# Selection matrices of a graph layer: two wide VectorE operations per group in place of one operation per edge tile

**Trace summary.** How to read it: one execution, slowest core, us unless ns; L and a number is a source line. 1 busy time by engine, 2 the same in 40 slices (tenths; PEclk the granted TensorE clock), 3 DMA queues, 4 the chain that set the end, 5 groups by cost and what they waited for, 6 DMA issues and landing times.

```text
span 2222.3 us, 47831 instructions
## 1 busy us (share of the span) xinstructions
PE 1888.7 (85%) x13211; PEld 1775.1 (80%) x13211; DVE 1244.2 (56%) x5840; ACT 620.1 (28%) x2088; POOL 1593.0 (72%) x1671
## 2 busy tenths in 40 slices
PE   0198988988998998898898888889889898898897
PEld 0098888888887888888888888888888888788887
DVE  7535555655556555565555655555555555555654
ACT  6502222222222222222222222222222222222223
POOL 0477777777777777777777777777777777777771
PEclk9999899888889889888888998988888889988888
DMA  9644444444444444444444444444444444444441
GB/s 358 241 115 120 126 125 119 126 122 123 125 118 125 119 125 125 119 125 118 125 125 118 125 119 126 125 118 125 119 126 125 118 125 119 125 126 118 125 119 46
DMA packets 126843, 287.47 MB, mean 129 GB/s; under 512 B 31808, under 2 KB 69568, under 8 KB 126688
## 3 DMA queue, kind: packets, MB, share of 16 engines
q0 software_dynamic: 79728, 217.82, 34.3%
q1 hardware_dynamic: 45072, 56.48, 7.8%
q10 hardware_dynamic: 2016, 12.85, 1.4%
HBM read 261.33 MB, written 25.69 MB: 129 GB/s over the span
## 4 chain that ended last, share of the span: by engine, by line
POOL 64%; issue 23%; PE 7%; ACT 2%; DVE 2%; POOLq 1%; DMA 1%; ACTq 0%; DVEq 0%
POOL rows L273 64%; PE p_agg L394 4%; ACT agg L339 2%; POOLq L230 1%; PE p_C L521 1%; DVE agg L936 0%; DMA rows<-xn,idx 0%; PE p_B L515 0%; PE p_A L666 0%; PE p_F L440 0%; PE p_E L563 0%; DVE sel L386 0%; PE p_A L663 0%; ACTq L343 0%; DVE cst L312 0%
## 5 line engine op out<-in xcount | busy, mean ns | idle before, releaser
L273 POOL DMA_INDIRECT rows<-xn,idx x1661 | 1590.7, 958 | 584.5 <-issue 501.4
L394 PEld LDWEIGHTS p_agg<-sel,rows 128*128 128x128 f32 x6644 | 870.2, 213 | 259.8 <-issue 116.6
L394 PE MATMUL p_agg<-sel,rows 128*128 128x64 f32 x6644 | 895.4, 298 | 209.6 <-DMA rows<-xn,idx 99.9
L386 DVE TENSOR_SCALAR sel<-iota_f,relc,wc 128x64 f32<-128x64 f32 x1661 | 410.3, 336 | 17.8 <-issue 0.2
L672 DVE TENSOR_TENSOR y<-p_A,agg 128x256 f32<-128x256 f32 x98 | 41.6, 425 | 330.4 <-PE p_A L666 330.4
L521 PE MATMUL p_C<-xn2T,wpk 128*128 128x128 f32 x1568 | 218.7, 300 | 0.0
L521 PEld LDWEIGHTS p_C<-xn2T,wpk 128*128 128x128 f32 x1568 | 211.2, 216 | 0.0
L529 DVE TENSOR_TENSOR glog<-p_B,wpk 128x4 f32<-128x4 f32 x98 | 15.9, 162 | 333.7 <-PE p_B L515 333.7
L538 ACT ACTIVATE gex<-glog,gmax 128x4 f32<-128x4 f32 x98 | 29.1, 297 | 519.3 <-DVE gmax L533 519.3
L550 ACT ACTIVATE e1T<-p_C,wpk 128x128 f32<-128x128 f32 x392 | 111.7, 368 | 65.7 <-PE p_C L521 65.7
L515 PE MATMUL p_B<-xn2T,wpk 128*128 128x128 f32 x784 | 127.7, 313 | 0.0
(11 more groups left out here) (103 smaller groups left out, 2026.5 us busy)
## 6 DMA issues: line engine op xcount, KB each, us to landing
rows<-xn,idx POOLq DMA_INDIRECT x1661
agg<-in_x SPq DMA_DIRECT2D x14, 896.0 KB, 8.0
xn<-agg ACTq DMA_DIRECT2D x14, 896.0 KB, 8.2
xnt<-xn SPq DMA_DIRECT2D x98, 128.0 KB
xt<-in_x SPq DMA_DIRECT2D x98, 128.0 KB
out<-y SPq DMA_DIRECT2D x98, 128.0 KB
wpk<-in_packed SPq DMA_DIRECT2D x1, 2315.0 KB, 13.0
src_i<-in_src SPq DMA_DIRECT2D x1, 833.0 KB, 11.9
```

Source lines behind the costliest of these rows:

```text
L273: nc.gpsimd.indirect_dma_start(rows[:, st.par, k, :], None, xn, bass.IndirectOffsetOnAxis(idx[:, st.par, k:k + 1], 0)).then_inc(rows_lande ...
L386: last = nc.vector.tensor_scalar(sel[:, g, k - K0[g], :], iota_f[:], relc[:, k:k + 1], wc[:, k:k + 1], ALU.is_equal, ALU.mult)
L394: last = nc.tensor.matmul(bank_[:, c * WIN:(c + 1) * WIN], rows[:, st.par, K0[g] + k, c * P:(c + 1) * P], sel[:, g, k, :], start=(k == 0), ...
```

**Old kernel.**

- median of 3 runs: 2225.89 us (2224.95 to 2226.03)
- the profiled execution's own time: 2224.19 us
- its span: 2222.3 us
- PE (TensorE matmul) busy: 1888.7 us, 85%
- POOL (GpSimd) busy: 1593.0 us, 72%
- DVE (VectorE) busy: 1244.2 us, 56%
- ACT (ScalarE) busy: 620.1 us, 28%

**Task.**

```python
def gnn(x, src, dst, edge_weight):
    msgs = edge_weight[:, None] * x[src]
    agg = segment_sum(msgs, dst, num_segments=12500)
    h = (1.0 + eps[0]) * x + agg
    h = relu(h @ w1 + b1)
    return h @ w2 + b2

x = x + gnn(layernorm(x), src, dst, edge_weight)
x = x + ffn(layernorm(x))      # shared MLP + top-2 of 4 experts
```

**Change tried.** The loop of `tensor_scalar` operations in `edge_select` (compare with the index, multiply by the weight, one edge tile of 64 columns at a time) is replaced by two `tensor_tensor` operations over all 5 or 6 edge tiles of the group (320 or 384 columns): the comparison, a wait for it on a new semaphore, and the multiplication in place. The index and weight columns are read with a stride of zero along the 64 columns.

```diff
+        sel_step = sem("sel_step")
...
             wait(dve, rel_ready, st.n + 1)
             wait(dve, rows_used, J - GROUPS + 1)
-            for k in range(K0[g], K0[g] + st.tiles(g)):
-                last = nc.vector.tensor_scalar(sel[:, g, k - K0[g], :], iota_f[:], relc[:, k:k + 1], wc[:, k:k + 1],
-                                               ALU.is_equal, ALU.mult)
-            last.then_inc(sel_ready, 1)
+            K = st.tiles(g)
+            shape = [P, K, WIN]
+            s_ = slice(K0[g], K0[g] + K)
+            nc.vector.tensor_tensor(sel[:, g, 0:K, :], iota_f[:].unsqueeze(1).to_broadcast(shape),
+                                    relc[:, s_].unsqueeze(2).to_broadcast(shape), ALU.is_equal).then_inc(sel_step, 1)
+            dve.wait_ge(sel_step, J + 1)
+            nc.vector.tensor_tensor(sel[:, g, 0:K, :], sel[:, g, 0:K, :],
+                                    wc[:, s_].unsqueeze(2).to_broadcast(shape), ALU.mult).then_inc(sel_ready, 1)
```

**Predicted.** The prediction took GpSimd's stream of gathers to bound the kernel. To 2225 us before it added 49 us of gather delay, chosen between estimates of 38 and 83 us, with nothing for VectorE's saving: 2275 us, range 2236 to 2345.

**Effect.** Slower: a run takes 1.2% more time than it did.

The changed kernel takes 2252.45 us (median of 4 runs, 2250.53 to 2252.67) against 2225.42 us before (4 runs, 2220.55 to 2226.03): 27.0 us more, a ratio of 1.0124 with a 95% interval of 1.0107 to 1.0142. It is slower, by 1.2%. The profiled execution after took 2250.53 us, with a span of 2248.7 us.

The account below looks back on a forecast made before the run.

Parts of the forecast that it names:

- The gathers set the end, VectorE doesn't: GpSimd's 1661 gathers, about 0.95 us each with 0.30 us of issue before, make 2076 us; VectorE's selection runs beside them.
- The wide operations take about 0.56 us for 384 columns and save VectorE 0.3 us per group, worth nothing: VectorE's selection: two wide operations take about 1.2 us against 1.50 us for six, off the path, so little or no gain.
- A gather that begins inside an operation with two SBUF inputs is held, one inside the narrow tensor_scalar chain is not: GpSimd gathers beginning inside VectorE's line 463 take 1.16 or 1.04 us, not 0.95; inside the tensor_scalar chain they keep 0.95.
- The size, 49 us, a value between 38 and 83 us: Total delay of GpSimd's gathers by the new two-input operations, taken as 49 us, giving 2275 us; slower had chance 0.80.
- The upper figure: Gather delay growing with columns as at line 463, 0.1 us for 256: 2176 columns per step, 0.85 us per step, 83 us.
- The lower figure: Gathers held only when beginning inside a wide operation: 0.8 of every 1.25 us, 0.2 us each, 294 groups, 38 us.
- The strongest way to no change: reads with a stride of zero don't hold GpSimd: In the wide selection operations, such reads spare the gathers and time stays at 2225 us; within 0.2% had chance 0.15.

**Why the prediction was right, and which term was mis-sized.**

The main cause: GpSimd's stream of 1661 gathers sets the time, and a gather that begins while VectorE runs a wide operation with two inputs in SBUF is held until that operation is nearly over. The change replaced narrow one-input operations, which held gathers for 0.8 us in all, by wide two-input ones, which held them for 31.6 us. The gathers' busy time rose by 25.8 us and the kernel's time by 27.0 us. With one SBUF input in each of the two wide operations, the time fell back to 2221.3 us.

- *The gathers set the end, VectorE doesn't.* Right. The idle time before the gathers stayed at 584.6 us within 0.1 in the kernel before, the changed one and the five others that were run; all differences of the median times went with their busy time, within 1.2 us. A kernel with 130 us more VectorE work than before took 3.2 us less.
- *The wide operations take about 0.56 us for 384 columns and save VectorE 0.3 us per group, worth nothing.* The duration was right: 0.56 us. So was the saving on the selection operations themselves, whose busy time fell from 410.3 to 313.8 us over 293 groups, 0.33 us per group. VectorE's busy time as a whole fell by half of that, 48.5 us, since the narrow operations had in part run under their neighbours. It brought nothing, as the run with more VectorE work shows from the other side.
- *A gather that begins inside an operation with two SBUF inputs is held, one inside the narrow tensor_scalar chain is not.* Right in kind; the narrow operations held a little too, 14 gathers for 0.8 us. Giving only the multiplication or only the comparison two SBUF inputs cost 24.4 and 12.7 us, so each of them does it.
- *The size, 49 us, a value between 38 and 83 us.* This is the term that missed; 27.0 us was measured, inside the forecast range but near half of the sum. No row set the 49 between the two figures, and it was too high. The upper figure took the delay to grow with the columns. That fell: the same columns in two-input operations of 64 held gathers for 4.2 us only, since a gather nearly always waits for the rest of one operation. The lower figure, 38 us, took the two operations to catch a gather over 0.8 of every 1.25 us, for 0.2 us. A gather that begins in the last 0.13 us loses nothing, one that begins in the first 0.05 us makes the operation wait instead (19 did), and many starts fell elsewhere: 145 gathers were held over 293 groups (0.49 per group, not 0.64), for 0.22 us each, which makes 31.6 us. The bias addition, which the sum took as unchanged, held gathers for 4.5 us less than before, because the starts had moved against it. With the narrow operations' 0.8 us gone as well, that leaves 26.3 us, and the gathers' busy time rose by 25.8.
- *The strongest way to no change: reads with a stride of zero don't hold GpSimd.* Not so. The comparison has a stride of zero on both inputs, and when it alone had two SBUF inputs, 61 of 63 gathers that the rule says it should hold were held, and the time rose by 12.7 us.

What stays open is what the gather needs at its start that VectorE has then. The rule of the hold (the operation's end less the gather's start less 0.13 us) would fit a read of the gather's indices from SBUF just after its start, and the Trainium skill, "SBUF — State Buffer", section "Who interferes with whom", ties the contention of two-input operations to GpSimd's reads. No run here changed what a gather reads, so that was argued and not shown. Nor was it shown why the starts fall as they do: the multiplication held gathers for 25.6 us beside a one-input comparison and for 14.6 us beside a two-input one.

**What to carry to other kernels.**

Where GpSimd issues gathers that set the time, look at VectorE's operations for how long each keeps two SBUF inputs, and not for how long it takes: fewer and wider cut VectorE's time by 48.5 us here and cost 27 us. Keep such operations short, or put one input in PSUM, or give them one SBUF input and look in the trace whether they take the short form (384 columns in 0.42 us in place of 0.56), which still holds gathers. Find the loss by the gathers' durations in the timeline, held ones beside the VectorE operation in which they begin; the kernel before was already paying about 9 us for a single bias addition per step.

**What the runs showed of the hardware that had not been expected.**

- A wide tensor_scalar with one SBUF input has a short form and a long one. As the comparison, 384 columns took 0.42 us undisturbed and 320 columns 0.54 us; as the multiplication both were short, 0.42 and 0.39 us. The short form held gathers, the long one hardly: 28 of 43 inside the comparison of 384 columns, one of 32 inside that of 320. The Trainium skill, "VectorE: DVE Perf Modes", section "What auto-detection actually checks", names a faster mode for an operation with a single source in SBUF and its destination there, where the outermost dimensions of both are even or equal; the short form fits it. Six edge tiles are an even number and five an odd one; what put the comparison of five outside the short form was not tested.
- The hold works both ways. A gather that begins shortly before the operation has got under way is not held, and the operation is longer: 0.59 to 0.63 us in place of 0.56 for the two-input operation, up to 0.49 in place of 0.42 for the short form. The short form alone also waited for a gather that had begun 0.5 to 0.7 us before it, as below, where 384 columns took 0.54 us with both operations on one SBUF input; the two-input operations of the changed kernel kept their 0.56 us there.

```profile
1199.83 0.95 POOL L274 DMA_INDIRECT rows<-xn,idx  x1 [0.31 <-issue]
...
1200.42 0.54 DVE L389 TENSOR_SCALAR sel<-iota_f,relc 128x384 f32<-128x384 f32 x1
```

- 64 columns at a time with two SBUF inputs took 0.15 us each in a row of six (0.90 us), so twelve of them made 1.8 us per group against 1.5 us for the six operations of before, and still the kernel was no slower.
- A hold isn't a fixed share of the overlap: the same multiplication, at the same length of 0.56 us, cost 14.6 or 25.6 us with nothing changed but the operation ahead of it.
